# A two-pass graph kernel: more groups stored in pass 1, fewer built in pass 2, and a load cut into 96 partitions and a row

**Profile.** How to read it: one execution, slowest core, us unless ns; L and a number is a source line. 1 busy time by engine, 2 the same in 40 slices (tenths; PEclk the granted TensorE clock), 3 DMA queues, 4 the chain that set the end, 5 groups by cost and what they waited for, 6 DMA issues and landing times.

```text
span 1563.4 us, 29250 instructions
## 1 busy us (share of the span) xinstructions
PE 1422.8 (91%) x10142; PEld 1304.6 (83%) x10143; DVE 1106.3 (71%) x2955; ACT 564.4 (36%) x989; POOL 1150.0 (74%) x1225
## 2 busy tenths in 40 slices
PE   3589799979997997999799799979999999999996
PEld 3478688868886986899688688869999999999995
DVE  6668769969995996899699779974654445345553
ACT  2245355535554553555355355520201101101010
POOL 7777777777777777777777777746777777777774
PEclk9889999989998998999899999999999999999998
DMA  3355556555555655565556555564656766666651
GB/s 98 93 140 146 143 134 157 154 136 148 152 147 143 157 146 136 153 156 149 140 147 156 145 145 154 146 216 151 214 160 223 249 187 218 213 224 214 200 181 36
DMA packets 161573, 250.39 MB, mean 160 GB/s; under 512 B 54787, under 2 KB 128515, under 8 KB 152204
## 3 DMA queue, kind: packets, MB, share of 16 engines
q1 hardware_dynamic: 111260, 173.90, 32.3%
q0 software_dynamic: 38784, 59.65, 20.3%
q10 hardware_dynamic: 11376, 14.90, 3.7%
HBM read 160.45 MB, written 87.88 MB: 159 GB/s over the span
## 4 chain that ended last, share of the span: by engine, by line
PE 78%; DMA 9%; DVE 5%; POOL 5%; issue 2%; DVEq 1%; ACT 1%; POOLq 0%; SPq 0%; ACTq 0%
PE ps_hid L657 15%; PE ps_xt L691 10%; DMA b_table<-shared 8%; PE ps_win L602 8%; PE ps_xt L768 7%; PE ps_hid L768 6%; PE ps_hid L691 6%; PE ps_xt L629 6%; POOL rows L532 5%; PE ps_hid L654 4%; PE ps_bt L762 4%; PE ps_win L861 4%; PE ps_hid L740 2%; PE ps_xt L740 2%; PE ps_bn L720 1%
## 5 line engine op out<-in xcount | busy, mean ns | idle before, releaser
L532 POOL DMA_INDIRECT rows<-in_x_nat,idx x782 | 741.7, 948 | 240.2 <-issue 235.6
L532 POOL DMA_INDIRECT rows<-x1s_table,idx x398 | 376.0, 945 | 144.9 <-issue 119.1
L657 PE MATMUL ps_hid<-mats,large 128*128 128x192 f32 x1568 | 324.6, 330 | 0.0
L657 PEld LDWEIGHTS ps_hid<-mats,large 128*128 128x128 f32 x1568 | 272.1, 194 | 20.0 <-issue 1.0
L957 ACT ACTIVATE large<-ps_hid 128x768 f32<-128x768 f32 x196 | 159.0, 811 | 200.6 <-PE ps_hid L657 200.6
L1335 DVE TENSOR_TENSOR shared<-cell,ps_fix 128x1650 f32<-128x1650 f32 (+3 forms) x136 | 221.1, 1626 | 0.0
L691 PE MATMUL ps_xt<-shared 128*128 128x275 f32 x768 | 212.3, 398 | 8.2 <-DVE shared L1335 8.2
L629 PE MATMUL ps_xt<-ident,rows 128*96 128x128 f32 x784 | 109.5, 286 | 82.3 <-ACT shared L997 82.1
L997 ACT ACTIVATE shared<-ps_xt 128x550 f32<-128x550 f32 x192 | 120.9, 630 | 150.2 <-DMA b_table<-shared 90.6
L629 PEld LDWEIGHTS ps_xt<-ident,rows 128*96 128x96 f32 x784 | 94.0, 133 | 88.9 <-ACT shared L997 84.2
L691 PEld LDWEIGHTS ps_xt<-shared 128*128 128x128 f32 x768 | 140.4, 191 | 29.4 <-DVE shared L1335 8.5
(11 more groups left out here) (192 smaller groups left out, 1870.7 us busy)
## 6 DMA issues: line engine op xcount, KB each, us to landing
b_table<-shared SPq DMA_DIRECT2D x288, 275.0 KB
large<-b_table SPq DMA_DIRECT2D x72, 1100.0 KB
rows<-in_x_nat,idx POOLq DMA_INDIRECT x782
large<-in_edge_t ACTq DMA_DIRECT2D x96, 128.0 KB
rows<-x1s_table,idx POOLq DMA_INDIRECT x398
large<-in_x_t SPq DMA_DIRECT2D x7, 339.5 KB
x_nat<-in_x_nat SPq DMA_DIRECT2D x7, 336.0 KB
x1s_table<-x_nat ACTq DMA_DIRECT2D x45, 48.0 KB
```

Source lines behind the costliest of these rows:

```text
L532: nc.gpsimd.indirect_dma_start(out=rows[slot][:, k, :], out_offset=None, in_=table, in_offset=bass.IndirectOffsetOnAxis(ap=idx[:, TG * g + ...
L657: mm = nc.tensor.matmul(ps_hid[j][:, HC * q:HC * (q + 1)], feat[u][:, P * m:P * (m + 1)], w1[:, :], start=False, stop=(q == 1))
```

**Old kernel.**

- measured, median of 3 (lowest to highest): 1567.81 us (1563.61 to 1568.67)
- profiled execution, its own time / span: 1565.18 / 1563.4 us
- TensorE busy: 1422.8 us (91%)
- VectorE busy: 1106.3 us (71%)
- ScalarE busy: 564.4 us (36%)
- GpSimd busy: 1150.0 us (74%), and 0.30 us between two gathers
- one gather: 0.945 us, next one 1.25 us after its start
- groups stored / built / gathered: 36 / 8 / 54
- sums of a turn of two stored groups: 98 matmul records, 0.154 us from one to the next: 15.1 us
- pass 1, 300 to 600 us: TensorE 277.0, VectorE 251.1, ScalarE 155.5, GpSimd 227.1 us busy, 240 gathers, granted clock 0.96
- pass 2, 1200 to 1350 us: TensorE 150.0, VectorE 69.0, ScalarE 14.6, GpSimd 113.4 us busy, 121 gathers, DMA share 0.66, 215 GB/s
- 330 to 334 us, in one of the seven waits: TensorE and ScalarE 0, DMA share 0.51, granted clock 0.50
- last gather starts / matmul that waits for it: 1544.45 / 1547.69 us

**Reference program.**

```python
# layer 1: gated messages
edge_input = concat([x[src], edge_attr])                       # 96 + 32
messages = gelu(edge_input @ mW1 + mb1) @ mW2 + mb2
gates = sigmoid(gelu(edge_input @ gW1 + gb1) @ gW2 + gb2)
aggregated = segment_sum(messages * gates, dst)
h = x + gelu(concat([x, aggregated]) @ uW1 + ub1) @ uW2 + ub2
x = layernorm(x + layernorm(h) * ln_g + ln_b)
# layer 2: GCN with self-loops
norm = dinv[src] * edge_weight * dinv[dst]
x = layernorm(x + segment_sum((x @ W)[src] * norm, dst) + b)
```

**Change tried.** Pass 1 makes four and three tiles in turn, so 42 groups are stored, three are built, and 53 are gathered; pass 2 has 25 turns instead of 27, in another order. The ring of one-hots has seven places (before: two halves of three). To make room, the third buffer of finished cells lies in dst_i, the ones and the window offsets lie in prod, and two temporaries move to x1b. The turned features are loaded as 96 partitions and a row, where one transfer of 97 partitions stood. The checks on the constants are left out below.

```diff
-ROW = 24
-STARTS = (0, 3, 5, 8, 10, 12, 14, 16, 18, 20, 22)
+ROW = 19
+STARTS = (0, 2, 5, 8, 10, 12, 14, 16, 18)
-SHAPES = 'P B PP PP B PP PP B PP PP PP B PP PP B PP PP B PP PP PP B PP PP B PP P'.split()
+SHAPES = 'P B PP PP PP PP PP PP B PP PP PP PP PP PP PP PP PP B PP PP PP PP PP P'.split()
-MADE = (3, 3)
+MADE = (4, 3)
-MOST = max(MADE)
+SLOT = [MADE[0] * (n % 2) for n in range(BATCHES)]
+RING = sum(MADE)
-TAKES = (0, 0, 3, 3, 3, 3, 3, 2, 1, 2, 0, 3, 1, 1, 2, 2, 3, 3, 2, 1, 1, 3, 1, 2, 3, 3, 3)
+TAKES = (0, 2, 3, 2, 3, 3, 3, 1, 3, 2, 1, 3, 3, 3, 0, 3, 3, 1, 1, 2, 2, 2, 3, 2, 2)
...
-        ready_b = [shared[:, RING * (CELLS + P) + CELLS * i:RING * (CELLS + P) + CELLS * (i + 1)] for i in range(READY)]
+        ready_b = [shared[:, RING * (CELLS + P) + CELLS * i:RING * (CELLS + P) + CELLS * (i + 1)] for i in range(READY - 1)]
+        ready_b.append(dst_i[:, 0:CELLS].bitcast(fp32))
...
+        ones = prod[:, :, :].rearrange("p k c -> p (k c)")[:, 0:P]
+        win_i = prod[:, :, :].rearrange("p k c -> p (k c)")[:, P:P + NW].bitcast(i32)
...
-                        eng.wait_ge(s_nodes[c], 32)
+                        eng.wait_ge(s_nodes[c], 48)
...
             def nodes(c):
                 b = slice(CHUNK * c, CHUNK * (c + 1))
-                sp.dma_start(x_t[:, P * CHUNK * c:P * CHUNK * (c + 1)], t["x_t"][:, P * CHUNK * c:P * CHUNK * (c + 1)]).then_inc(s_nodes[c], 16)
+                cols = slice(P * CHUNK * c, P * CHUNK * (c + 1))
+                sp.dma_start(x_t[0:ND, cols], t["x_t"][0:ND, cols]).then_inc(s_nodes[c], 16)
+                sp.dma_start(x_t[ND:ND + 1, cols], t["x_t"][ND:ND + 1, cols]).then_inc(s_nodes[c], 16)
                 sp.dma_start(x_nat[:, b, :], t["x_nat"].rearrange("(b p) c -> p b c", p=P)[:, b, :]).then_inc(s_nodes[c], 16)
...
# step1 of TensorE
-                more = building and FIRST[n + 1] - FIRST[n] == 3
+                made = FIRST[n + 1] - FIRST[n] if building else 0
...
-                    if more and half == 1:
+                    if building and half == 1:
                         if last:
                             pe.wait_ge(s_tile_out, FIRST[n] + 1)
                         else:
                             pe.wait_ge(s_feat, g + 2)
                         tile_cells(FIRST[n] + 1, 0, n, g)
...
                 if u == 0 and not (isinstance(g, int) and g == 0):
                     window1(g - 1, 1, easy)
+                if made == 4:
+                    pe.wait_ge(s_tile_out, FIRST[n] + 2)
+                    tile_cells(FIRST[n] + 2, 0, n, g)
                 if building:
                     pe.wait_ge(s_gelu, 2 * g + 2)
                     tile_cells(FIRST[n + 1] - 1, 1, n, g)
...
-                r = MOST * (n % 2) + i - FIRST[n]
+                r = SLOT[n] + i - FIRST[n]
...
# step1 of ScalarE
+                if made == 4:
+                    tile_copy(FIRST[n] + 2, 0)
                 if building:
                     tile_copy(FIRST[n + 1] - 1, 1)
...
-            high8 = flat(h_g[:, :, :])[:, 0:DT].bitcast(i32)
-            low8 = flat(h2[:, :, :])[:, 0:DT].bitcast(i32)
+            high8 = flat(x1b[:, :, :])[:, 0:DT].bitcast(i32)
+            low8 = flat(x1b[:, :, :])[:, DT:2 * DT].bitcast(i32)
```

More of the change, by code:

```diff
@@ L101 @@
 TURNS2, PLACE, PARTS = second_pass()
-assert FIRST[BATCHES] == len(STORED) * TG and set(MADE) == {3} and not set(EARLY) & set(SITES)
+assert FIRST[BATCHES] == len(STORED) * TG and set(MADE) <= {3, 4} and len(MADE) == 2 and not set(EARLY) & set(SITES)
 assert all(a + b <= HOTS for a, b in zip(TAKES, TAKES[1:]))
@@ L130, in gnn_kernel @@
         before = sb("before", [P, NG])
-        ones = sb("ones", [P, P])
         ones_b = sb("ones_b", [P, P], bf16)
-        shared = sb("shared", [P, max(TG * (CELLS + P), 2 * TG * (LATE_C + P) + 2 * LATE_B * TW, 2 * MOST * (CELLS + P) + READY * CELLS)])
+        shared = sb("shared", [P, max(TG * (CELLS + P), 2 * TG * (LATE_C + P) + 2 * LATE_B * TW, RING * (CELLS + P) + (READY - 1) * CELLS)])
         iota_i = shared[:, 2560:2560 + HW].bitcast(i32)
-        win_i = sb("win_i", [P, NW], i32)
         win_off = sb("win_off", [P, NW])
@@ L189, in gnn_kernel @@
         hot_low = shared[:, TG * CELLS:TG * (CELLS + P)].rearrange("p (k c) -> p k c", k=TG)
-        RING = 2 * MOST
         ring_place = shared[:, 0:RING * CELLS].rearrange("p (k c) -> p k c", k=2 * RING)
@@ L1360, in tile_hots @@
                     ks = [i % TG for i in tiles if i // TG == p]
-                    r = MOST * (n % 2) + TG * p + ks[0] - FIRST[n]
+                    r = SLOT[n] + TG * p + ks[0] - FIRST[n]
                     last = hots(STORED[p], ks, ring_low[:, r:r + len(ks), :], ring_place[:, 2 * r:2 * (r + len(ks)), :])
```

**Forecast.** The prediction took GpSimd's gathers as the bound: 1028.7 + 389 x 1.25 + 19 gave a span of 1534 us; with slot waits staying in part and some 4 us above the span, 1541 us, range 1531 to 1554.

**Outcome.** New time over old: 1.732, so slower.

The changed kernel takes 2714.5 us (median of 8 runs, 2713.8 to 2715.0) where the kernel before takes 1567.8 us: a ratio of 1.732, 95% interval 1.730 to 1.734. The forecast was 1541 us.

The account below looks back on a forecast made before the run.

Parts of the forecast that it names:

- 48 tiles more: Pass 1: 48 more tiles made, at 0.93 us of TensorE each, 45 us added.
- the waits behind the feature loads: Pass 1: ScalarE's seven store waits, 90.6 us; nearly all of TensorE's 82.1 us behind them expected to go.
- eight gathers fewer: Pass 2: 390 gathers instead of 398 on the path, 10.0 us less.
- The rival: Pass 1: store waits stay, caused by the loads' bulk; pass 1 grows 45 us; about 1594 us; slower had 0.06.
- the gathers limit what pass 1 can win: End of pass 1: TensorE gains some 37 us or more, but the gathers allow only 13.3 us.
- the tail: End of pass 2: from the start of the last gather to the end, 18.95 us before, taken as 19.
- the saved TensorE time of pass 2: Pass 2: three more stored turns against five fewer built ones free about 34 us of TensorE, off the path.
- allowances in the sum: Whole kernel: GpSimd's slot waits (8.2 us before) may stay in part; measured time some 4 us above the span.

**Why the prediction was wrong.**

**The step that failed is one that was never written down: that the kernel would still run its usual program.** The forecast said 1541 us because pass 1 would make 48 tiles more, the waits behind the feature loads would go, and pass 2 would need eight gathers fewer. Of these three only the cut loads were in what ran. The changed kernel made no tile, stored none, and gathered all 98 groups in pass 2 (782 gathers instead of 398). The cause is the new list of groups whose cells are made: it holds group 2, one of whose tiles reaches over 13 nodes where 11 are allowed. A guard in the preamble counts such tiles and sends all engines into the general program. With that one number changed in the kernel before (the second place of a row 2 instead of 3) it took 2715.0 us, as the changed kernel did (2714.5). With the number put back to 3 in the changed kernel, and its second built turn moved from place 8 to 4, the usual program ran and took 1548.5 us beside 1564.7.

**Where the 1148 us lie.** The node blocks between the passes run alone and put the first gather from the node table off from 1042 to 1496 us; 782 gathers at 1.25 us take 979 us instead of 502; the output blocks at the end run one after another, 236 us after the last gather instead of 19.

**The rival was the wrong one.** The forecast put its slower case at 1594 us, from the waits for stores staying. With the load left in one piece the usual program of the change (built turn at place 4) took 1607.3 us, so that case had the direction right and was 13 us low; the loss that came was twenty-seven times as large (1147 against 43 us). A chance of 0.06 for slower left no room for a kernel with a branch on its data.

**What the profile was read for held, once the usual program ran.** That the load of 97 partitions causes the seven waits of ScalarE for stores: with only this load cut, in the kernel before, they vanished, and with it back in one piece in the usual program of the change they returned (85.9 us; 90.6 before). That the gathers limit what pass 1 can win: with only the load cut, 82 us of TensorE's waits were removed, the gathers from the node table started 12.5 us earlier (13.3 forecast), and 9.1 us of time came out.

**One term of the sum was too small: the tail.** The forecast put the saved TensorE time of pass 2 off the path of the gathers and carried over 19 us from the last gather to the end. In the usual program it was 27.5 us, as TensorE took up the last rows late. There are six stored groups more than before, and TensorE waits 13.5 us for their loads where it waited 0.7; 7.3 us of these lie behind its last wait for gathered rows. That the loads made this tail longer is argued from these waits; no run separates them from the new order of the turns. The gathers from the node table also began 2.7 us later than forecast (1031.4 against 1028.7). Of these 11 us together (8.5 and 2.7) some 4 us were covered by allowances in the sum that weren't used, and that kernel took 1548.5 us where 1541 was forecast.

**97 partitions.** The Trainium skill, page "DMA: Bandwidth & Descriptors", section "Why a DMA increments its semaphore by 16 and not by 1", says that a transfer is dealt to the largest number of DMA engines, 16 at most, that divides the sizes of the slowest dimension on both sides; its examples are 16 for 96 partitions and 1 for 127. By that rule 97, a prime, gives one engine. The runs agree with it: 12.9 us of ScalarE's wait per load (90.6 / 7) with one transfer of 97, and none with 96 and a row. No trace here shows on which engines the load ran.

**The usual program of the change had a second fault.** With the built turn at place 8 four parts of the output fall due in one turn, and the waits for the third, the output buffer and the next turn close a circle. This is read from the code; it was not run. By this reading the guard hid it: on inputs without a wide tile in the chosen groups, that program would stand still.

**What to carry to other kernels.**

Before summing what a change does to a path, ask what decides that this path is taken. When a constant feeds a guard on the data (here, which groups may have no wide tile), evaluate the guard for the new constant on the actual inputs; here it decided over 1147 us. A profile whose instruction groups have vanished (no stores into b_table at all) says "other program" before any timing does. And an engine that never pauses, such as GpSimd with a gather every 1.25 us, caps what the removal of another engine's waits can give: 82 us removed gave 9.

**What was not expected of the hardware.**

The gathers kept their pace beside very different work: the last of the 782 of pass 1 starts at 980.7 us in the general program, with a DMA share of 0.26 and 57 GB/s, and at 983.5 us in the kernel before, with 0.56 and 145 GB/s. In the long pass 2 of the general program TensorE is busy 2.8 us of every 10, and the granted clock of that whole stretch is 0.50, the lower of its two levels (1.2 GHz); 16 matmul records on gathered rows take 2.82 us there and 1.51 us at full clock in the kernel before. As TensorE waits for the gathers there (710.6 us in all), the lower clock does not set the pace.
